# A bound on the row gathers of a four-part graph network, so that slots of foreign edges are skipped

**Trace summary.** One profiled execution on the slowest core, in us unless ns is written; L12 is line 12 of the kernel. 1 busy time (PEld: TensorE's weight loads), 2 busy tenths in 40 slices (PEclk: granted clock), 3 DMA queues, 4 the chain that ended last, 5 costly groups with the idle time before them and its releaser, 6 DMA issues. The chain is left out here.

```text
span 5345.8 us, 69318 instructions
## 1 busy us (share of the span) xinstructions
PE 4165.2 (78%) x18116; PEld 2786.9 (52%) x18116; DVE 2981.4 (56%) x10134; ACT 2061.3 (39%) x5016; POOL 2977.4 (56%) x3074
## 2 busy tenths in 40 slices
PE   1366667765999489989999979999788856665776
PEld 1244434443555266644444457777688843344655
DVE  2433337774222489975554533333577769995666
ACT  0022224443111133335555535555222247773444
POOL 0276657776777223322222265554577757776776
PEclk9899989998777699999999989999899977776676
DMA  9276666674111355544444445554699967774555
GB/s 303 55 194 190 188 197 207 209 212 132 55 55 55 125 156 173 170 143 145 143 145 145 133 133 165 160 164 152 218 309 308 309 176 209 211 202 126 156 159 149
DMA packets 1135965, 913.63 MB, mean 171 GB/s; under 512 B 146273, under 2 KB 1004796, under 8 KB 1134873
## 3 DMA queue, kind: packets, MB, share of 16 engines
q1 hardware_dynamic: 1036505, 664.58, 41.6%
q0 software_dynamic: 94288, 206.16, 13.4%
q10 hardware_dynamic: 4784, 38.46, 2.2%
HBM read 585.39 MB, written 361.84 MB: 177 GB/s over the span
## 5 line engine op out<-in xcount | busy, mean ns | idle before, releaser
L1245 POOL DMA_INDIRECT ga_win<-scratch_big,c_idx x392 | 373.1, 952 | 245.0 <-issue 96.4
L631 POOL DMA_INDIRECT sa_win<-scratch_big,c_idx x392 | 372.1, 949 | 164.3 <-issue 116.1
L1245 POOL DMA_INDIRECT gb_win<-scratch_big,c_idx x392 | 381.9, 974 | 125.3 <-issue 118.6
L1245 POOL DMA_INDIRECT gc_win<-scratch_big,c_idx x392 | 372.8, 951 | 124.3 <-issue 115.6
L1245 POOL DMA_INDIRECT sb_win<-scratch_big,c_idx x392 | 372.5, 950 | 124.5 <-issue 118.3
L1245 POOL DMA_INDIRECT po_win<-scratch_big,c_idx x392 | 372.2, 949 | 124.4 <-issue 112.5
L2597 POOL TENSOR_TENSOR ff_small<-ff_small,ff_half_pow 128x4 f32<-128x4 f32 x98 | 98.8, 1008 | 538.7 <-DVE ff_small L2565 538.7
L1422 POOL TENSOR_TENSOR at_sumT<-at_outT,at_xT 128x512 f32<-128x512 f32 x98 | 151.6, 1547 | 408.4 <-DVE at_hT L1554 305.8
L1680 PE MATMUL ga_prow<-c_wg,ga_h1T 128*128 128x256 f32 x1568 | 354.6, 379 | 1.8 <-ACT ga_outb L1721 1.8
L1680 PEld LDWEIGHTS ga_prow<-c_wg,ga_h1T 128*128 128x128 f32 x1568 | 297.8, 190 | 84.3 <-issue 48.8
L1721 ACT ACTIVATE ga_outb<-ga_prow,c_dinv 128x256 f32<-128x256 f32 x392 | 153.8, 475 | 271.8 <-PE ga_prow L1680 271.8
(11 more groups left out here) (562 smaller groups left out, 11179.4 us busy)
## 6 DMA issues: line engine op xcount, KB each, us to landing
scratch_big<-ga_outb SPq DMA_DIRECT2D x98, 512.0 KB, 3.4
gb_rin<-scratch_big SPq DMA_DIRECT2D x98, 512.0 KB, 5.4
at_win<-scratch_msga SPq DMA_DIRECT2D x392, 68.5 KB, 1.9
scratch_big<-in_x ACTq DMA_DIRECT2D x2, 12544.0 KB, 99.7
sa_xT<-in_xT SPq DMA_DIRECT2D x98, 256.0 KB, 3.1
scratch_sT<-sa_hT SPq DMA_DIRECT2D x98, 256.0 KB, 3.4
scratch_big<-sa_hrow SPq DMA_DIRECT2D x98, 256.0 KB
sb_hT<-scratch_sT SPq DMA_DIRECT2D x98, 256.0 KB, 3.7
```

The costliest lines, as they stand in the source:

```text
L631: pool.indirect_dma_start(out=win[:, k, b, :], out_offset=None, in_=C.big[0:B2, :], in_offset=bass.IndirectOffsetOnAxis(ap=C.idx[:, 0, at: ...
L1245: pool.indirect_dma_start(out=win[:, k, b, :], out_offset=None, in_=table, in_offset=bass.IndirectOffsetOnAxis(ap=idx[:, at:at + 1], axis= ...
```

**Starting point.**

- median of the runs: 5357.65 us
- the profiled execution: 5347.65 us, span 5345.8 us
- TensorE busy: 4165.2 us (78%)
- VectorE busy: 2981.4 us (56%)
- GpSimd busy: 2977.4 us (56%)
- ScalarE busy: 2061.3 us (39%)
- queue of the GpSimd DMAs: 94288 packets, 206.16 MB, 13.4% of 16 engines
- queue of the SyncE DMAs: 1036505 packets, 664.58 MB, 41.6%

**Reference program.**

```
def sage_conv(x, src, dst, W_l, b_l, W_r, n_nodes):
    msg = x[src]
    agg = jax.ops.segment_sum(msg, dst, num_segments=n_nodes)
    cnt = jax.ops.segment_sum(jnp.ones((src.shape[0],), x.dtype), dst, num_segments=n_nodes)
    mean = agg / jnp.maximum(cnt, 1.0)[:, None]
    return mean @ W_l.T + b_l + x @ W_r.T
...
x = _layernorm(x + sage, twice)                 # stages sa, sb
x = _layernorm(x + transformer_conv_and_ffn)    # stages es, at, ff
x = _layernorm(x + log_softmax(gcn, 3 times))   # stages ga, gb, gc
x = _layernorm(x + relu(mean_pool(x) @ W + b))  # stage po
```

**Modification.** An edge of a window whose destination lies outside the block (relative number under 0 or 128 and more) has 262144 added to its source number, by three more VectorE operations for each of the 15 parts in sa, ahead of the index operations. The gathers of the six stages get a bound, the table's last row, and an index above it raises no error: that slot is not written. So that a slot never holds anything but finite numbers, VectorE clears the whole ring of buffers once at the start of each stage, and the gathers of the stage wait for that.

```diff
+ABSENT = 262144.0
...
+            pool.wait_ge(win_clear, 1)
             for t in range(NT):
...
                     pool.indirect_dma_start(
                         out=win[:, k, b, :], out_offset=None, in_=C.big[0:B2, :],
-                        in_offset=bass.IndirectOffsetOnAxis(ap=C.idx[:, 0, at:at + 1], axis=0)).then_inc(gathered[k], 16)
+                        in_offset=bass.IndirectOffsetOnAxis(ap=C.idx[:, 0, at:at + 1], axis=0),
+                        bounds_check=B2 - 1, oob_is_err=False).then_inc(gathered[k], 16)
...
-            c = Chain(dve, chain_made, 10)
+            c = Chain(dve, chain_made, 13)
...
                 c.link(V.tensor_tensor(C.wrel[:, at, 1], C.wrel[:, at, 1], C.wbase[:, at], ALU.subtract))
+                c.link(V.tensor_scalar(tmp, C.wrel[:, at, 1], 0.0, None, ALU.is_lt))
+                c.link(V.scalar_tensor_tensor(tmp, C.wrel[:, at, 1], float(P), tmp, ALU.is_ge, ALU.add))
+                c.link(V.scalar_tensor_tensor(C.wmeta[:, at, 0], tmp, ABSENT, C.wmeta[:, at, 0], ALU.mult, ALU.add))
                 for m, base in enumerate((B1, B2, B3 // 2)):
...
             convert(0)
+            nc.vector.memset(win[:, :, :, :], 0.0).then_inc(win_clear, 1)
             over.vector(dve)
...
+            nc.vector.memset(win[:, :, :, :], 0.0).then_inc(win_clear, 1)
             over.vector(dve)
...
             pool.indirect_dma_start(
                 out=win[:, k, b, :], out_offset=None, in_=table,
-                in_offset=bass.IndirectOffsetOnAxis(ap=idx[:, at:at + 1], axis=0)).then_inc(gathered[k], 16)
+                in_offset=bass.IndirectOffsetOnAxis(ap=idx[:, at:at + 1], axis=0),
+                bounds_check=table.shape[0] - 1, oob_is_err=False).then_inc(gathered[k], 16)
```

More of the change, by code:

```diff
@@ L579, in sage1_phase @@
         hid_ps, hT_ready, row_ps, row_ready = sem("hid_ps"), sem("hT_ready"), sem("row_ps"), sem("row_ready")
+        win_clear = sem("win_clear")
         over = Overflow(nc, C, "sage1", sb, sem, pover[:, :], D, C.big[0:B2, :], B1, 0, 2)
```

**Predicted.** The prediction took GpSimd's 1960 gathers in five of the six gather stages to bound the kernel, with ga waiting for TensorE. Its terms were 5357.65 + 7 + 20 - 5, about 5380 us, range 5240 to 5490.

**Outcome.** Run time went up by 1.7%.

The changed kernel took 5446.46 us (median of four runs, 5440.11 to 5457.42), the kernel before 5356.0 us in the same number of runs: an estimated ratio of 1.0174, with a 95% interval of 1.0153 to 1.0195, so some 90 us slower. The prediction was 5380 us.

What follows compares the result with a forecast made beforehand.

Steps and rivals of the forecast that it cites:

- What bounds the kernel: In five of six gather stages GpSimd's own rate, about 1.25 us per gather, sets the time; only ga waits for TensorE.
- The price of the bound: On the 1960 gathers of the path, comparing the 128 indices adds about one per cent, 10 ns each, so 20 us.
- the other two terms: About 7 us added in sa by three VectorE operations per part, and 5 us taken off in gb by fewer bytes.
- The bytes are worth little: In the gather stages, removing about half of the gathered rows gains little, as GpSimd's time follows instructions and indices.
- the 5 us for them in gb: Relief of gb's full DMA engines gives at most 392 x 24 ns = 9.4 us; 5 us were counted.
- The three added VectorE operations per part: In sa, where gathers wait for indices, operations of about 0.2 us each add about 7 us over 11 exposed parts.
- The clears cost nothing: At each stage's start, clears of about 2 us, 3 in gb, fit under GpSimd's 5 to 6 us store wait.
- The rival that would have made it faster: In the gathers, GpSimd's time follows rows requested: 95 ns less each, about 5200 us; faster overall had chance 0.31.

**Why the direction was right and the size was not.**

- **The main cause.** A gather with a bound takes GpSimd about 53 ns longer, 1000 ns by the median instead of 947, whatever the indices are, and the six gather stages (sa, sb, ga, gb, gc, po) have 392 of them each. With the bound kept and no slot skipped the kernel took 5447.39 us, as long as the changed kernel with its 5446.46; with all of the change but the bound it took 5352.71 us, the time of the kernel before (ratio 1.0007, 0.9997 to 1.0016). In sb, gc and po the gathers stand back to back, and each stage grew by 392 x 53 ns, 20 to 21 us.

- **What bounds the kernel: right but for sa.** The prediction said that in five of the six gather stages GpSimd's own rate sets the pace, 0.95 us and 0.3 us of issue for each gather, and that in ga TensorE does. After the change the stages sb, gb, gc and po lengthened by just what their gathers did, and ga by 1.4 us, while its waits for TensorE fell from 143 to 123 us. The fifth stage, sa, grew by only 3.9 us, because another wait in it shrank (below).

- **The price of the bound: the step that failed.** It was supposed to be one per cent of a gather, 10 ns and 20 us in all, with no row to rest on. It is 53 ns. At the 1960 gathers that the prediction counted on the path that is 104 us, 84 more than it allowed for, which is more than the whole miss of 66 us. The forecast of slower rested on this supposition, as the other two terms nearly cancel (7 us added, 5 given back); so the direction came out right partly by luck. The gathers without a bound in the same program, those of the edge stage, stayed at 946 ns. The extra instruction that sets each bound isn't it: with the bound in a register, 2346 instructions fewer, a gather still took 1001 ns. The Trainium skill, "Perfetto Trace Analysis", section "Summary: the profiler window per engine type", says that the reported end of a DMA issued by GpSimd is the end of descriptor generation, not of the transfer. The runs agree: with 206, 117 or 28 MB in GpSimd's queue the gathers of sb took 1001, 1003 and 1000 ns.

- **The bytes are worth little: right, but the 5 us for them in gb were wrong, and so was their mechanism.** Fetching all rows again, with the bound kept, changed nothing that can be measured (5447.39 us, with half of them skipped 5446.46). The prediction gave 5 us back in gb, the stage with rows of 1 KB, because its DMA engines were full and its gathers 24 ns longer than the others'. The engines were relieved, from a busy share of 0.99 to 0.82, and gb still lost more than any other stage, 26.1 us. Its gathers are longer where they begin while VectorE multiplies two operands that both lie in SBUF: with the first operand read from PSUM instead, the mean gather of gb fell from 1042 to 1002 ns and the stage's gathers ended 15.2 us sooner. Most of the other 5 us of gb's loss (26.1 less 20.8) lies there too: 46 gathers began during that product before the change and 61 after it, and what they took beyond the median adds up to 8.6 and 13.1 us.

- **The three added VectorE operations per part: mis-sized, and the wait behind them misjudged.** Seven us were counted in sa, where GpSimd waits for the indices that VectorE makes; each does take 0.2 us, but with them and without the bound the wait for the indices in sa only rose from 40.6 to 42.7 us. With the bound it fell to 24.6 us. So sa paid 3.9 us and not 21. This was not foreseen, and it is the main reason why 104 us of longer gathers became some 90 us. That slower gathers leave VectorE more time to be ahead would fit, but it is not shown, and it is not all: with every slot skipped the gathers were as long and the wait was 16.9 us.

- **The clears cost nothing: right.** The ring of tile buffers takes 1.77 us to clear in sa and 2.62 us, the longest, in gb, under the 5 to 6 us for which GpSimd waits at the start of a stage for the store of the loop ahead of it.

- **The rival that would have made it faster: refuted.** It was that GpSimd's time goes with the rows that it really requests. With all slots skipped, a gather of sb still took 1000 ns, and the DMA packets stayed at 94288.

What stays open is what the 53 ns are spent on inside the gather, whether a bound that raises an error costs the same, and why the one run with every slot skipped took 20 us less than the changed kernel, 9.5 of them in sa; no run here tells.

**What to carry to other kernels.**

Where the trace shows gathers back to back on GpSimd with a constant idle time before each, the price of one instruction, times their number, is the stage's time, and the bytes behind it are not. Where the stage also waits for another engine, that wait can take up the price: sa and ga grew by 3.9 and 1.4 us, the four others by 20 to 26. An option of that instruction has to be priced from one measured instance before it is spread over 2352; here 53 ns on 1250 came with a saving of 43% of the gathered bytes that was itself worth nothing that could be measured. A stage whose gathers are a little longer than another's deserves a look at what VectorE does beside them before the DMA engines are blamed.

**What the hardware showed beyond the expected.**

- A skipped slot costs as much of GpSimd's time as a fetched one: 1001, 1003 and 1000 ns in sb with none, about half and all slots skipped, and 94288 packets each time.
- A gather by GpSimd that begins while VectorE runs a product of 128x512 with both operands in SBUF is held up, by up to half a microsecond (1483 ns against a median of 1002 in gb); one that is already running when the product begins is not (61 of them took 1003 ns on average in the changed kernel). With one operand in PSUM the longest gather of gb was 1114 ns. The Trainium skill, "SBUF — State Buffer", section "Who interferes with whom", says that a VectorE instruction with two SBUF inputs contends with a GpSimd instruction that reads SBUF, its second input coming through a shared read interface. The gather reads its indices from SBUF, and the run with the operand moved to PSUM agrees.
